# Softmax numerators kept in PSUM, and VectorE's step in another order

## What was changed

Four edits, all in `attention`:

1. The float32 buffer `prob_long` in SBUF is gone. The long exponential is written over its own scores in PSUM, and `high_long` and `low_long` read it there.
2. A score buffer is therefore free only when `low_long` has read it: long scores of s wait for `lo_ready` of s - 2 and no longer for `exp_ready[LONG]` of s - 2. The long exponential waits for nothing but its minimum.
3. ScalarE: `high_short` of s - 1 stands between the two exponentials of s, no longer behind both.
4. VectorE: `low_long` of s - 1 stands between the two minima of s, `low_short` of s - 1 right behind the short minimum, and `outputs` last.

```diff
-        prob = [sb("prob_short", [P, 2, 512], F32), sb("prob_long", [P, 2, S], F32)]
+        prob = sb("prob_short", [P, 2, 512], F32)
...
-                    mm = nc.tensor.transpose(flip[:, at], prob[SHORT][:, s % 2, at], ident[:])
+                    mm = nc.tensor.transpose(flip[:, at], prob[:, s % 2, at], ident[:])
...
                     if s >= 2:
-                        pe.wait_ge(exp_ready[LONG], s - 1)
+                        pe.wait_ge(lo_ready, s - 1)
                     scores(s, LONG)
...
                 act.wait_ge(shift_ready[kind], s + 1)
-                if s >= 2:
-                    act.wait_ge(lo_ready if kind == LONG else flip_mm, s - 1)
-                nc.scalar.activation(prob[kind][:, s % 2, 0:width(s, kind)], score_of(s, kind), ACT.Exp,
+                if kind == SHORT and s >= 2:
+                    act.wait_ge(flip_mm, s - 1)
+                out = score_of(s, LONG) if kind == LONG else prob[:, s % 2, 0:width(s, SHORT)]
+                nc.scalar.activation(out, score_of(s, kind), ACT.Exp,
...
-                nc.scalar.activation(prob_hl[:, s % NHL, 0:n], prob[LONG][:, s % 2, 0:n], ACT.Copy).then_inc(hi_ready, 1)
+                nc.scalar.activation(prob_hl[:, s % NHL, 0:n], score_of(s, LONG), ACT.Copy).then_inc(hi_ready, 1)
...
                 exp(s, LONG)
-                exp(s, SHORT)
                 if s >= 1:
                     high_short(s - 1)
+                exp(s, SHORT)
                 high_long(s)
...
-                nc.vector.tensor_tensor(prob_hl[:, s % NHL, n:2 * n], prob[LONG][:, s % 2, 0:n], prob_hl[:, s % NHL, 0:n],
+                nc.vector.tensor_tensor(prob_hl[:, s % NHL, n:2 * n], score_of(s, LONG), prob_hl[:, s % NHL, 0:n],
                                         ALU.subtract).then_inc(lo_ready, 1)
...
                 if s < STEPS:
                     least(s, LONG)
+                if 1 <= s <= STEPS:
+                    low_long(s - 1)
+                if s < STEPS:
                     least(s, SHORT)
+                if 1 <= s <= STEPS:
+                    low_short(s - 1)
                 t = s - LAG
                 if t >= 0 and t % 2 == 1:
                     outputs(t)
-                if 1 <= s <= STEPS:
-                    low_long(s - 1)
-                    low_short(s - 1)
```

## Where the time went without the edit

| | us | share of the span |
|---|---|---|
| PE (TensorE matmul) busy | 1351.9 | 88% |
| DVE (VectorE) busy | 1106.7 | 72% |
| ACT (ScalarE) busy | 947.2 | 62% |
| POOL (GpSimd) busy | 778.1 | 51% |
| mean granted TensorE clock | 0.984 | |

### Profiler output for the unedited kernel

How to read it: one execution, slowest core, us unless ns; L and a number is a source line. 1 busy time by engine, 2 the same in 40 slices (tenths; PEclk the granted TensorE clock), 3 DMA queues, 4 the chain that set the end, 5 groups by cost and what they waited for, 6 DMA issues and landing times. The chain is left out here.

```text
span 1538.7 us, 34029 instructions
## 1 busy us (share of the span) xinstructions
PE 1351.9 (88%) x13328; PEld 1001.2 (65%) x13328; DVE 1106.7 (72%) x1697; ACT 947.2 (62%) x1722; POOL 778.1 (51%) x760
## 2 busy tenths in 40 slices
PE   4899986889999889999889899889999888699997
PEld 3687764566666666666666666666666665588886
DVE  3755545788888888888888888888888898422221
ACT  3544434777777777777777777777777777311111
POOL 0211102776776776776776777676776670000000
PEclk9999997999999999999999999999999999899999
DMA  4011005888899888989888998978999798533331
GB/s 155 29 55 55 27 28 143 134 155 168 157 165 159 162 143 165 165 163 173 142 155 160 162 174 155 158 145 162 175 157 171 132 152 156 185 123 123 123 123 68
DMA packets 505356, 211.58 MB, mean 138 GB/s; under 512 B 442496, under 2 KB 486272, under 8 KB 502272
## 3 DMA queue, kind: packets, MB, share of 16 engines
q1 hardware_dynamic: 494560, 184.47, 60.9%
q0 software_dynamic: 10656, 25.18, 7.0%
HBM read 58.60 MB, written 25.17 MB: 54 GB/s over the span
## 5 line engine op out<-in xcount | busy, mean ns | idle before, releaser
L737 ACT ACTIVATE prob_long_sb<-score_long,shift_sb 128x1024 f32<-128x1024 f32 (+3 forms) x256 | 245.0, 957 | 249.8 <-DVE shift_sb L853 249.6
L859 DVE TENSOR_TENSOR prob_hl_sb<-prob_long_sb,prob_hl_sb 128x1024 f16<-128x1024 f32 (+3 forms) x256 | 357.7, 1397 | 0.0
L853 DVE TENSOR_REDUCE shift_sb<-score_long 128x1 f32<-128x1024 f32 (+3 forms) x256 | 259.5, 1014 | 68.0 <-PE score_long L649 67.5
L828 POOL TENSOR_TENSOR ql_sb<-qf_sb,qh_sb 128x512 f16<-128x512 f32 x124 | 144.9, 1169 | 233.9 <-ACT qh_sb L757 233.9
L745 ACT ACTIVATE prob_hl_sb<-prob_long_sb 128x1024 f16<-128x1024 f32 (+3 forms) x256 | 232.5, 908 | 0.0
L646 PE MATMUL score_long<-key_hi,qh_sb 128*128 128x512 f16 (+3 forms) x512 | 176.3, 344 | 10.1 <-DVE ql_sb L914 9.2
L659 PE MATMUL flip<-ident_sb,prob_short_sb 128*128 128x128 f32 x640 | 117.4, 281 | 73.6 <-DVE ptl_short_sb L865 73.4
L845 POOL TENSOR_TENSOR qf_sb<-qf_sb,rot_sb 64x512 f32<-64x512 f32 x124 | 174.3, 1406 | 9.5
L678 PE MATMUL acc<-ch,prob_t_sb 128*128 128x65 f16 x1664 | 177.3, 194 | 0.6 <-DMA prob_t_sb<-prob_hl_sb 0.5
L821 POOL DMA_DIRECT2D rot_sb<-qf_sb x248 | 124.8, 508 | 104.6 <-DVE ql_sb L914 61.2
L680 PE MATMUL acc<-ch,prob_t_sb 128*128 128x65 f16 x1664 | 177.5, 192 | 0.0
(11 more groups left out here) (172 smaller groups left out, 3595.6 us busy)
## 6 DMA issues: line engine op xcount, KB each, us to landing
o_nat_sb<-o SPq DMA_DIRECT2D x18, 1024.0 KB, 5.0
o<-o_sb SPq DMA_DIRECT2D x32, 512.0 KB, 4.7
rot_sb<-qf_sb POOLq DMA_DIRECT2D x248, 64.0 KB, 3.5
wqk_sb<-wqk SPq DMA_DIRECT2D x32, 320.0 KB, 4.6
wo_sb<-wo SPq DMA_DIRECT2D x16, 512.0 KB, 4.0
y_in_sb<-y POOLq DMA_DIRECT2D x18, 256.0 KB, 3.0
x_sb<-x SPq DMA_DIRECT2D x4, 1024.0 KB, 4.7
y<-y_sb SPq DMA_DIRECT2D x16, 256.0 KB, 2.0
```

Source lines behind the costliest of these rows:

```text
L737: nc.scalar.activation(prob[kind][:, s % 2, 0:width(s, kind)], score_of(s, kind), ACT.Exp, bias=shift[:, s % (2 * WIN), kind:kind + 1], sc ...
L853: nc.vector.tensor_reduce(shift[:, s % (2 * WIN), kind:kind + 1], score_of(s, kind), AX.X, ALU.min).then_inc(shift_ready[kind], 1)
L859: nc.vector.tensor_tensor(prob_hl[:, s % NHL, n:2 * n], prob[LONG][:, s % 2, 0:n], prob_hl[:, s % NHL, 0:n], ALU.subtract).then_inc(lo_rea ...
```

## A guess before measuring

No engine is full, so order bounds the kernel, with VectorE's long rest stretched by GpSimd. Windows -0.17 x 30 = -5 and last blocks +1.6 total -3.5 us: 1540.6 becomes 1537.1, given as median 1541, range 1528 to 1554.

## Timing with the edit

Faster: a run takes 0.97% less time than it did.

The kernel after takes 1532.22 us in the median of four executions (1531.77 to 1532.77) against 1547.34 for the kernel before beside it (1543.99 to 1550.06): a ratio of 0.9903 with a 95% interval of 0.9878 to 0.9929. The change makes the kernel faster, by 0.9%, or 15.1 and 13.6 us in the two, where 3.5 were forecast. The likeliest case was the right one, and 1532 lies in its own range of 1528 to 1554, but the gain is four times the forecast one.

A forecast was written before the change was run, and what follows sets the result against it.

The forecast's parts named there:

- The likeliest case: Whole kernel: the forecast itself, a median of 1541 us, own range 1528 to 1554, chance 0.48.
- The collisions end: VectorE's long rest, read from PSUM, is no longer stretched beside GpSimd: 2.8 us a window of relief.
- the rest collides all the same: Rival at VectorE's long rest: still stretched beside GpSimd, about +1.1 us a window, 1574 us; chance 0.05.
- The loop: Every attention step: long scores wait for the long rest of s - 2; a window takes 32.76 instead of 32.93 us.
- the hop from VectorE's rest to TensorE's scores: Chain term from the end of VectorE's long rest to the start of TensorE's long scores, taken as 0.15 us.
- the loop weighs more: Rival on the chain's some twenty hops: 0.05 us more each, a window of 33.8, 1571 us; chance 0.18.
- the relief passes through: Rival: TensorE and VectorE find other work, all 2.8 us a window gained, 1460 us, or half, 1503; chance 0.22.
- The stall at u = 2: VectorE waits at `weights_low` for ScalarE's `weights_high`, then ends 0.47 us behind GpSimd's `query_low`; on the chain, there before too.
- the second segment: Chain stretch from long scores of u = 2 to those of u = 4, including the `weights_low` stall: 9.09 us.
- The exponential in PSUM: ScalarE's long exponential written over its scores: taken as unchanged, 1.12 us at 1024 columns.
- the rival at half speed: Rival at ScalarE: exponentials in place run at half speed, +2.3 us a window, 1613 us; chance 0.07.
- The blocks at the end: Last two blocks of four steps, without pieces and GpSimd: 14.26 us each instead of 13.45, +1.6 in all.

The follow-up runs named there:

- memset_before: Kernel before with GpSimd's four arithmetic lines of the attention replaced by memsets of the same tiles: 1478.57 us, ratio 0.9587 to the kernel before.
- psum_old_order: Kernel after with ScalarE's and VectorE's lists in the order of before, exponentials still in PSUM: 1607.22 us, ratio 1.0422 to the kernel before.
- weights_first: Kernel after with `weights_high` ahead of `query_high` at u = 2 on ScalarE: 1497.16 us, ratio 0.9692 to the kernel before.

## Review

### Why the prediction was right, and where its size was off

**The collisions end.** Forecast 0.82 and 0.95 us for 640 and 768 columns and 2.8 a window; measured 0.814 and 0.944, and 3.6 a window of VectorE's busy time. The long rest by itself, over the 28 windows before and after:

```profile
305.85:1229.15 923.30, 318.35 (x224) 1.00 0.88 159
...
309.52:1218.90 909.38, 226.94 (x224) 1.00 0.87 162
```

It is busy 91.4 us less, 3.3 a window. By the means of each shape over the whole traces it is twice (1747 - 814) + (1460 - 944) + (1144 - 1080) + (1238 - 1214) ns, 3.07; the forecast had left the longer two out. The other 0.3 of the 3.6 is no work saved: VectorE's other instructions, each by itself, take as long as before to within 0.1 a window in sum, and its instructions overlap a little more. The rival in which the rest collides all the same is dismissed by the two rows beside GpSimd, and the Trainium skill's fixed part for a PSUM source ("VectorE: DVE Perf Modes", the TRN2 errata), by which a window would have been 33.02, by 944 ns from PSUM against 950 from SBUF without collisions at 768 columns (memset_before): no difference in the direction of the rule.

**The loop.** Forecast: scores, minimum, rest, scores bind every step, so that the relief is lost but for a little. TensorE's long scores, one window of the kernel after, answer to the earlier trace rows:

```profile
716.33 0.39 PE L646 MATMUL score_long<-key_hi,qh_sb 128*128 128x512 f16 x1
...
724.54 0.39 PE L646 MATMUL score_long<-key_hi,qh_sb 128*128 128x512 f16 x1
...
727.79 0.39 PE L646 MATMUL score_long<-key_hi,qh_sb 128*128 128x512 f16 x1 [0.47 <-DVE prob_hl_sb L860]
...
733.47 0.39 PE L646 MATMUL score_long<-key_hi,qh_sb 128*128 128x512 f16 x1
...
741.35 0.39 PE L646 MATMUL score_long<-key_hi,qh_sb 128*128 128x512 f16 x1 [1.10 <-DVE prob_hl_sb L860]
...
744.60 0.39 PE L646 MATMUL score_long<-key_hi,qh_sb 128*128 128x512 f16 x1 [0.46 <-DVE prob_hl_sb L860]
...
748.79 0.39 PE L646 MATMUL score_long<-key_hi,qh_sb 128*128 128x512 f16 x1
```

From u = 0 to 2, 4, 6 and the next 0 the segments are 8.21, 8.93, 7.88 and 7.44, where 8.26, 9.09, 7.99 and 7.46 were forecast; the waits at u = 3, 6 and 7 have the rest as releaser, as was said they would. At u = 4 it is the weight load ahead of the scores that waits:

```profile
733.46 0.10 PEld L646 LDWEIGHTS score_long<-key_hi,qh_sb 128*128 128x128 f16 x1 [0.59 <-DVE prob_hl_sb L860]
```

The sum of the segments is 0.34 below the forecast 32.80, and 0.30 below the 32.76 that the forecast gave with ScalarE's 0.04. That is nearly all of the miss: a regular window falls by 0.46, from 32.94 to 32.48, instead of 0.17 (the mean by 0.50, since one of the 28 windows before took 33.86). The mis-sized term is the hop from VectorE's rest to TensorE's scores, taken as 0.15. VectorE's timeline of the same window gives it:

```profile
726.65 1.08 DVE L860 TENSOR_TENSOR prob_hl_sb<-score_long,prob_hl_sb 128x896 f16<-128x896 f32 x1
...
730.58 1.23 DVE L871 TENSOR_TENSOR wq_l_sb<-wq_f_sb,wq_h_sb 128x512 fp32r<-128x512 f32 x1 [1.51 <-ACT wq_h_sb L772]
731.74 0.81 DVE L854 TENSOR_REDUCE shift_sb<-score_long 128x1 f32<-128x640 f32 x1
732.47 0.94 DVE L860 TENSOR_TENSOR prob_hl_sb<-score_long,prob_hl_sb 128x768 f16<-128x768 f32 x1
...
740.08 1.21 DVE L860 TENSOR_TENSOR prob_hl_sb<-score_long,prob_hl_sb 128x1024 f16<-128x1024 f32 x1
```

732.47 + 0.94 to 733.47 is 0.06, 740.08 + 1.21 to 741.35 is 0.06, and 726.65 + 1.08 to 727.79 is 0.06. The 0.15 had been read where the f32 transposes wait; the f16 scores start sooner behind their releaser. It stands on the chain twice, 0.18 of the 0.34. The other 0.16 is spread over the four segments, 0.02 to 0.07 in each. ScalarE's shorter operations (below) may have 0.05 to 0.1 of it, which no run shows apart. Two slips in the prediction's sums change nothing: TensorE's 4.10 and 1.6 end at 5.7, not 5.8, and 1.076 against 0.953 is a step of 0.12, not 0.13.

That the forecast time came within 9 us is in part luck. The end of the collisions and the loop are worth tens of us each (64 and 38 above), the forecast was the small difference between them, and it came out at a quarter of what was measured.

The rival in which the loop weighs more (1571) needed hops longer than read, while the one that was off is shorter; it is dismissed. psum_old_order shows how near it lies, 4.2% slower with a longer loop. That the relief passes through (1460, or 1503) is dismissed by the waits: VectorE's for long scores rose by 68.8 us, 2.3 a window, beside the 19 more that it waits at L871. Forecast was a rise of 2.8 a window for the first alone.

**The stall at u = 2.** Forecast as part of the second segment, 9.09. Measured 8.93, and weights_first shows that it is on the chain. VectorE's wait in it grew from 29.1 to 48.1 us, and that comes with the order: 48.6 with the order alone, 28.4 with PSUM and the old order.

**The exponential in PSUM.** Taken as 1.12 with bounds 0.04 below and 0.85 above. Measured 1.088 at 1024 columns, against 1.119 before, and the copy out of PSUM 0.802 at 768 columns against 0.863: both gain a little, and the rival at half speed is dismissed. The copy gains 0.06, where 0.04 was forecast. The Trainium skill ("ScalarE: Activation LUTs", step by step) calls ScalarE's path to PSUM the faster one; the trace agrees, with 0.03 us.

**The blocks at the end.** Forecast 14.26, measured 14.07, between the last two 1024-column minima (VectorE's timeline, answering to the earlier trace rows):

```profile
1266.26 1.23 DVE L854 TENSOR_REDUCE shift_sb<-score_long 128x1 f32<-128x1024 f32 x1 [1.08 <-PE score_long L649]
...
1280.33 1.22 DVE L854 TENSOR_REDUCE shift_sb<-score_long 128x1 f32<-128x1024 f32 x1 [0.56 <-PE score_long L649]
```

This block is longer than before by 0.6, where 0.8 was forecast, and here the change costs time outright. All that lies behind the 28 windows is 1.7 longer, where 1.6 was forecast for the two last blocks; since it also holds the end of the regular windows and the last stage, that these two agree shows little.

**The DMA share.** Forecast near 0.85; over 28 windows it is 0.87, from 0.88.

### What to carry to other kernels

An operand moved to another memory to end a contention also moves the moment at which its buffer comes free: price the release (who waits for it, behind what it stands in its engine's list) before counting the relief, since the order can be worth more than the relief itself (1607 against 1532 us here). Take hops from a row of the same kind of instruction on the waiting side, for in a loop that repeats 30 times 0.09 us in two places is 5 us. And when the chain shows a stall that the change leaves alone, try that stall first: it was worth 2.6% in the kernel before, by one small edit.

### What was not expected of the hardware

GpSimd's memsets, busy 10.88 us of a window, did not stretch the rest that ran beside them (0.95 us at 768 columns), where its arithmetic on SBUF operands did (1.93). In the stage ahead of the attention, which no kernel here changes, the mean granted clock was 0.94 in the profiled execution before and 0.91 in the one after, whose attention started 3.3 us later, a quarter of the effect (in the repeat of the kernel after, at 0.94, it did not); two executions are best compared from one repeated event to another.
